# Rotary embedding in halves: the sine product swapped by ScalarE and added by VectorE a step later

**Profile.** One profiled execution on the slowest core, in us unless ns is written; L12 is line 12 of the kernel. 1 busy time (PEld: TensorE's weight loads), 2 busy tenths in 40 slices (PEclk: granted clock), 3 DMA queues, 4 the chain that ended last, 5 costly groups with the idle time before them and its releaser, 6 DMA issues. The chain is left out here.

```text
span 518.5 us, 10044 instructions
## 1 busy us (share of the span) xinstructions
PE 476.3 (92%) x2680; PEld 393.7 (76%) x2680; DVE 440.2 (85%) x1427; ACT 312.8 (60%) x709; POOL 321.6 (62%) x303
## 2 busy tenths in 40 slices
PE   1999999999999989877898999999999989999993
PEld 1788878888888878766676778887888868778871
DVE  6779999999999998876786678888888979799995
ACT  3554544444444444246887677777777766767772
POOL 1221177777777776678166002888888887777773
PEclk9999999999999999997999799999999999999997
DMA  8835999978999811157279776999999999998965
GB/s 261 268 115 188 355 346 323 343 273 304 341 341 338 308 39 40 40 191 253 105 256 339 256 271 239 285 287 283 286 289 286 298 302 306 323 327 306 317 203 164
DMA packets 63816, 134.74 MB, mean 260 GB/s; under 512 B 8208, under 2 KB 22928, under 8 KB 58768
## 3 DMA queue, kind: packets, MB, share of 16 engines
q1 hardware_dynamic: 51984, 116.78, 63.4%
q0 software_dynamic: 11776, 17.32, 13.6%
HBM read 29.82 MB, written 63.09 MB: 179 GB/s over the span
## 5 line engine op out<-in xcount | busy, mean ns | idle before, releaser
L916 POOL DMA_INDIRECT rows_in<-yrow,slots x128 | 126.3, 987 | 48.0 <-issue 36.0
L1453 DVE TENSOR_TENSOR hl<-hf,hh 128x512 fp32r<-128x512 f32 x156 | 110.2, 707 | 9.9 <-ACT hh L879 4.8
L875 ACT ACTIVATE hf<-qp,wst 128x512 f32<-128x512 f32 x104 | 72.2, 694 | 39.8 <-PE qp L502 33.1
L1451 DVE CAST hh<-hf 128x512 fp32r<-128x512 f32 x144 | 66.4, 461 | 19.1 <-ACT hf L875 18.8
L959 POOL DMA_INDIRECT yrow<-rows_out,slots x40 | 42.4, 1060 | 50.2 <-DMA rows_out<-yo 37.9
L975 POOL DMA_INDIRECT xres<-rows_out,slots x32 | 50.7, 1585 | 9.8 <-issue 9.8
L925 POOL TENSOR_TENSOR qrot<-q_c,q_s 128x512 f32<-128x512 f32 x16 | 20.4, 1273 | 52.1 <-DVE q_s L1201 52.1
L762 ACT ACTIVATE yrow<-xres,nb,rs 128x128 f32<-128x128 f32 x64 | 26.4, 482 | 43.2 <-DVE nb L1142 43.2
L500 PE MATMUL qp<-xT_h,wst 128*128 128x512 f32 x104 | 46.1, 444 | 5.3 <-DMA wst<-wres 3.3
L875 ACT ACTIVATE hf<-kvp,wst 128x512 f32<-128x512 f32 x52 | 36.0, 692 | 20.9 <-PE kvp L502 17.1
L861 ACT ACTIVATE yo<-gate_wo,wv 128x128 f32<-128x128 f32 x156 | 44.2, 371 | 1.1 <-PE gate_wo L495 1.1
(11 more groups left out here) (223 smaller groups left out, 1348.6 us busy)
## 6 DMA issues: line engine op xcount, KB each, us to landing
wst<-wres SPq DMA_DIRECT2D x39, 1030.5 KB, 5.4
rows_out<-tail SPq DMA_DIRECT2D x28, 1280.0 KB
xg<-rows_in SPq DMA_DIRECT2D x39, 272.0 KB
rows_out<-yo SPq DMA_DIRECT2D x39, 256.0 KB, 3.0
wraw<-in_w_experts SPq DMA_DIRECT2D x8, 512.0 KB, 4.3
out_x<-xres SPq DMA_DIRECT2D x16, 256.0 KB
rows_in<-tail SPq DMA_DIRECT2D x11, 272.0 KB, 3.1
rows_in<-yrow,slots POOLq DMA_INDIRECT x128, 5.2
```

The lines of the kernel that those rows point to most:

```text
L875: nc.scalar.activation(hf[n % N_H][:], hbank(t, c), ACT.Silu, bias=b_part(wst[t % NBUF], c, 1)).then_inc(s["h_silu"], 1)
L916: nc.gpsimd.indirect_dma_start(rows_in, bass.IndirectOffsetOnAxis(ap=slots[:, f, k, j:j + 1], axis=0), rows_of(f)[:, j, :], None).then_inc ...
L1451: nc.vector.tensor_copy(hh[n % N_H][:], hf[n % N_H][:]).then_inc(s["h_high"], 1)
L1453: nc.vector.tensor_tensor(hl[n % N_H][:], hf[n % N_H][:], hh[n % N_H][:].bitcast(F32), ALU.subtract).then_inc(s["h_low"], 1)
```

**Old kernel.**

| | before |
|---|---|
| median of 3 runs | 520.4 us |
| the profiled execution | 520.29 us, span 518.5 us |
| TensorE (PE) busy | 476.3 us, 92% of the span |
| VectorE (DVE) busy | 440.2 us, 85% |
| ScalarE (ACT) busy | 312.8 us, 60% |
| GpSimd (POOL) busy | 321.6 us, 62% |
| from 110 to 135 us, in the attention: PE / DVE / ACT / POOL busy | 24.59 / 23.59 / 12.06 / 19.12 us of 25 |
| granted TensorE clock from 110 to 135 us | 1.00 |

**Computes.**

```python
def rotate_half(x):
    x1, x2 = jnp.split(x, 2, axis=-1)
    return jnp.concatenate([-x2, x1], axis=-1)
...
    q = q * cos + rotate_half(q) * sin          # q, k: [B, S, H=8, DK=16]
    k = k * cos + rotate_half(k) * sin
    kv = jnp.einsum('bshd,bshe->bhde', k, v)
    ksum, vsum = k.sum(axis=1), v.sum(axis=1)
    num = jnp.einsum('bshd,bhde->bshe', q, kv) * scale + vsum[:, None, :, :]
    den = jnp.einsum('bshd,bhd->bsh', q, ksum) * scale + seq_len
    o = num / den[..., None] + lepe_conv(v, lepe_w, lepe_b)
    x = x + (o.reshape(Bb, Ss, H * DV) * o_gate) @ Wo.T
...
    top_v, top_i = jax.lax.top_k(gate_probs, TOP_K)
    out = sum over experts e of (silu(x @ w1[e] + b1[e]) @ w2[e] + b2[e]) * comb_w[..., e]
```

**Patch.** The features of q and k are permuted (through the weights, the tables and the head mask) so that the first halves of all heads lie on features 0 to 63 and the second halves on 64 to 127. The second projection of q is gone: VectorE multiplies the one projection by a rolled sine table into q_s, ScalarE copies q_s with its two halves of partitions swapped into q_t, and VectorE adds q_c and q_t a step later, after the low part of the value row. For k the two halves are now contiguous columns. The early table's small products move to after the output projection in the step, and their reads by VectorE to after the residual. In the routing, max_index (the places of the top values) comes before the subtraction that shifts the logits.

```diff
-N_PROJ = 5
+N_PROJ = 4
+HALF = P // 2
...
+        q_t = sa("q_t", [P, S])
...
# TensorE
-                    early_table(i)
+                    early_wait(i)
...
                     project(qp[:, 0:512], 0, par, "q_psum")
-                    project(qp[:, 512:1024], 1, par, "qp_psum")
                 if on(i, 4):
                     rank(i - 4)
                 if on(i, 2):
                     leave_attention(i - 2)
+                early_table(i)
...
# ScalarE, at the end of its step
+                if on(i, 0):
+                    after(act, "q_sin", b + 1)
+                    after(act, "q_rot", b)
+                    nc.scalar.copy(q_t[0:HALF, :], q_s[HALF:P, :])
+                    nc.scalar.copy(q_t[HALF:P, :], q_s[0:HALF, :]).then_inc(s["q_turned"], 1)
...
# GpSimd
-                if on(i, 0):
-                    after(pool, "q_sin", b + 1)
-                    after(pool, "num_psum", b - 1)
-                    nc.gpsimd.tensor_tensor(qrot[par][:], q_c[:], q_s[:], ALU.add).then_inc(s["q_rot"], 1)
...
# VectorE, routing
                 link(last, 5)
+                for j in range(n * SUB):
+                    last = nc.vector.max_index(top_at[:, j, :], top8[:, j, :], lgs[:, j, :])
+                link(last, 6)
                 after(dve, "ex_ready", b)
                 nc.vector.tensor_tensor(lg[:, w], lgs[:, w], top8[:, w, 0:1].to_broadcast([P, n * SUB, E]), ALU.subtract
                                         ).then_inc(s["lg_sub"], n)
-                for j in range(n * SUB):
-                    last = nc.vector.max_index(top_at[:, j, :], top8[:, j, :], lgs[:, j, :])
-                link(last, 6)
...
# VectorE, step
                     nc.vector.tensor_tensor(vrow[low, 0:D], kvp[low, 0:D], vrow[low, 0:D].bitcast(F32),
                                             ALU.subtract).then_inc(s["v_low"], 1)
-                    early_read(i)
+                    after(dve, "q_turned", c + 1)
+                    nc.vector.tensor_tensor(qrot[o][:], q_c[:], q_t[:], ALU.add).then_inc(s["q_rot"], 1)
...
-                    after(dve, "qp_psum", b + 1)
-                    nc.vector.tensor_tensor(q_s[:], qp[:, 512:1024], sinT, ALU.mult).then_inc(s["q_sin"], 1)
+                    after(dve, "q_turned", b)
+                    nc.vector.tensor_tensor(q_s[:], qp[:, 0:512], sinT, ALU.mult).then_inc(s["q_sin"], 1)
...
                 if on(i, 2):
                     residual(d)
+                early_read(i)
...
                     def halves(v, t):
-                        return v.rearrange("p j (h t e) -> p j h t e", h=H, t=2)[:, :, :, t, :]
+                        return v[:, :, t * HALF:(t + 1) * HALF]
...
+BY_HALF = np.arange(D).reshape(H, 2, DK // 2).transpose(1, 0, 2).reshape(-1)
...
-        "w_proj": np.concatenate([wq.T, wq[rot].T, wg.T, wk.T, wv.T], axis=1),
+        "w_proj": np.concatenate([wq[BY_HALF].T, wg.T, wk[BY_HALF].T, wv.T], axis=1),
```

More of the change, by code:

```diff
@@ L271, in build @@
             st1_ready st2_ready mv1_ready mv2_ready ve_ready ln_log ln_rs nb_ready xn_ready xnT_psum xnTh_ready xnTl_ready
-            q_psum qp_psum q_sin q_rot kvp_psum k_sin ktok_ready vtok_ready conv_psum g_psum g_saved
+            q_psum q_sin q_turned q_rot kvp_psum k_sin ktok_ready vtok_ready conv_psum g_psum g_saved
             kv_psum vs_psum v_row v_low v_ends ks_masked num_psum rden_ready att_ready a_tr o_ready
@@ L515, in keys_values @@
                     dst = kvp[:, 2 * j * D:2 * (j + 1) * D]
-                    nc.tensor.matmul(dst, xnT_h[par][:, rows], wproj_h[:, 3:5, :], start=True, stop=False)
-                    nc.tensor.matmul(dst, xnT_h[par][:, rows], wproj_l[:, 3:5, :], start=False, stop=False)
-                    last = nc.tensor.matmul(dst, xnT_l[par][:, rows], wproj_h[:, 3:5, :], start=False, stop=True)
+                    nc.tensor.matmul(dst, xnT_h[par][:, rows], wproj_h[:, 2:4, :], start=True, stop=False)
+                    nc.tensor.matmul(dst, xnT_h[par][:, rows], wproj_l[:, 2:4, :], start=False, stop=False)
+                    last = nc.tensor.matmul(dst, xnT_l[par][:, rows], wproj_h[:, 2:4, :], start=False, stop=True)
                 return last
@@ L563, in _, with early_wait @@
             early = KV[:, 2 * D:2 * D + RE]
+            def early_wait(i):
+                if i in (EARLY_AT + 1, EARLY_AT + 3):
+                    pe.wait_ge(s["early_read"], (i - EARLY_AT + 1) // 2)
             def early_table(i):
                 if i == EARLY_AT:
+                    after(pe, "ks_masked", i)
                     after(pe, "rt", (EARLY_FROM - 1) * RT_STEPS + 9)
@@ L570, in early_table @@
                                      start=True, stop=True).then_inc(s["cum_psum_e"], 1)
-                if i == EARLY_AT + 1:
-                    pe.wait_ge(s["early_read"], 1)
                 if i == EARLY_AT + 2:
+                    after(pe, "ks_masked", i)
                     pe.wait_ge(s["touch_e"], 1)
@@ L576, in early_table @@
                 if i == EARLY_AT + 3:
-                    pe.wait_ge(s["early_read"], 2)
+                    after(pe, "ks_masked", i)
                     pe.wait_ge(s["pick_e"], 1)
@@ L581, in early_table @@
                                      ).then_inc(s["table_psum_e"], 1)
-                if i == EARLY_AT + 4:
-                    pe.wait_ge(s["table_e"], 2)
             pe.wait_ge(s["first_in"], 16)
@@ L593, in step @@
                     after(pe, "vtok_ready", c + 1)
-                    nc.tensor.matmul(kvp[:, 0:D], xsum[o][:].to_broadcast([P, P]), wproj[:, 4, :], start=True, stop=True).then_inc(s["vs_psum"], 1)
+                    nc.tensor.matmul(kvp[:, 0:D], xsum[o][:].to_broadcast([P, P]), wproj[:, 3, :], start=True, stop=True).then_inc(s["vs_psum"], 1)
                     after(pe, "ktok_ready", c + 1)
                     after(pe, "ks_masked", c)
-                    early_table(i)
+                    early_wait(i)
                     for j in range(SUB):
@@ L648, in step @@
                         after(pe, "x2_ready", i - 1)
-                    project(GW[:], 2, par, "g_psum")
+                    project(GW[:], 1, par, "g_psum")
                 if on(i, -1):
@@ L933, in step @@
                         to_experts(f, 0, range(SUB - 1, SUB))
-                        to_experts(f, 1, range(SUB - 1))
-                    if on(i, 4):
-                        to_experts(f, 1, range(SUB - 1, SUB))
+                        to_experts(f, 1)
                 elif on(i, 4):
@@ L1165, in split_convolution @@
                 dve.wait_ge(s["late_in"], 16)
-                nc.vector.tensor_tensor(wconv[:], lrows, wproj[:, 4:5, :].to_broadcast([P, TAPS, D]),
+                nc.vector.tensor_tensor(wconv[:], lrows, wproj[:, 3:4, :].to_broadcast([P, TAPS, D]),
                                         ALU.mult).then_inc(s["wsplit"], 1)
@@ L1473, in rope_tables @@
     sign = np.where(np.arange(DK) < DK // 2, -1.0, 1.0).astype(np.float32)
-    cos = np.tile(np.cos(emb).astype(np.float32), (1, H))
-    sin = np.tile(np.sin(emb).astype(np.float32) * sign[None, :], (1, H))
+    cos = np.tile(np.cos(emb).astype(np.float32), (1, H))[:, BY_HALF]
+    sin = np.tile(np.sin(emb).astype(np.float32) * sign[None, :], (1, H))[:, BY_HALF]
     return cos, sin
@@ L1483, in head_masks @@
     each = (head[:, None] == np.arange(H)[None, :]).astype(np.float32)
-    return np.concatenate([full, each], axis=1) * np.float32(DK ** -0.5)
+    return (np.concatenate([full, each], axis=1) * np.float32(DK ** -0.5))[BY_HALF]
 def constants():
@@ L1494, in constants @@
     return {
-        "cos_t": cos.T, "sin_t": sin.T, "head_mask": head_masks(), "ident": np.eye(P, dtype=f),
+        "cos_t": cos.T, "sin_t": np.roll(sin, HALF, axis=1).T, "head_mask": head_masks(), "ident": np.eye(P, dtype=f),
         "tables_k": np.stack([cos, sin]).reshape(2, SUB, P, D).transpose(2, 0, 1, 3),
@@ L1515 @@
     g = {n: np.asarray(v) for n, v in inputs.items()}
-    rot = np.arange(D).reshape(H, 2, DK // 2)[:, ::-1].reshape(-1)
     wq, wk, wv, wg = (g[f"L0_attn_{n}"] for n in ("Wq", "Wk", "Wv", "Wg"))
```

**Estimate beforehand.** VectorE's chain from kvbd to q_s was taken to bound the attention loop. The add's +8.3 us, +0.5 us for first and last steps and -0.5 to -1 us at the start made 528 us, range 519 to 531.

**After the run.** The edit cost 3.2% of the run time.

The changed kernel took 535.2 us (median of 4 runs, 534.5 to 541.4) against 519.8 us of the kernel before on the same chip: a ratio of 1.0316, 95% interval 1.0274 to 1.0359, slower by 15.4 us. The profiled executions have spans of 518.5 and 532.7 us, 14.2 us apart.

What follows compares the result with a forecast made beforehand.

Steps and rivals of the forecast that it cites:

- what bounds the loop: Steady attention steps: between kvbd and the attention product (3.32 us) VectorE sets the pace and TensorE has time to spare.
- the 8.3 us that were charged: 128x512 add in VectorE's chain ahead of q_c: 0.69 us in each of steps 4 to 15, +8.3 us.
- the prediction's way to a faster kernel: If TensorE's own work bounds the loop, three products off the path save 11 us: 509.4 us; chance of faster 0.17.
- the saving on the subtraction of the routing: Places before the shift: lg no longer waits behind max_index (0.90 us); VectorE already waits 0.17 us, so nothing moves.
- ScalarE's swap runs a step ahead ... neither lies on the loop: Attention steps: ScalarE's swap a step ahead and the add no longer on GpSimd are both off the loop.
- The saving of 0.5 to 1 us at the start: Kernel start: smaller projection weights to load and split, -0.5 to -1 us.
- TensorE's longer wait: Beside the VectorE chain: three products taken from TensorE, 0.69 us a step, mostly turn into a longer wait.
- twelve steps of the same price: Steps 4 to 15, which also place tokens: 0.69 us slower in each, +8.3 us.

**Why the prediction was right in direction and too small.**

**The main cause.** The change put a 0.69 us VectorE add between the key-value product and the attention product, the stretch of each step in which TensorE waits for VectorE. It took 535.2 us; with only that add moved ahead of VectorE's wait for the key-value product it took 523.8 us, and with ScalarE's copies also placed behind the halving of the expert weights 518.6 us, level with the kernel before (ratio 0.9982, 0.9949 to 1.0014). Over the kernel before on the same chips that is 15.4, 4.2 and -0.9 us: the add's place cost some 11 us, falls of the clock included, and the copies' place the other 5. Taken in the other order, the copies alone gave 3.7 us (532.6 against 520.9, 11.7 over the kernel before) and the add then 12.6. The prediction had the add. The step of it that failed is the one that put the copies at nothing, and its sum had no term for falls of TensorE's clock.

**Right: what bounds the loop.** The prediction said that VectorE's run of instructions from kvbd (made from the key-value product) to q_s (the product with the sine) sets the start of the attention product, that an add in it costs 0.69 us a step, and that the products taken from TensorE only lengthen its wait. From kvbd to the attention product the time went from 3.32 to 4.05 us, and the wait from 0.21 to 1.61. An add that nobody reads, put at that place in the kernel before, cost 9.2 us (530.1 against 520.9), near the 8.3 us that were charged. Three idle products a step, put back into the changed kernel, did no harm (534.2 us): TensorE's own work doesn't bound the loop, and the prediction's way to a faster kernel, by which those products are worth 11 us, doesn't exist here.

**Right: the saving on the subtraction of the routing moves nothing.** With the places of the top values found first, this subtraction fell from 0.90 to 0.17 us, and VectorE's idle time before kvbd rose from 0.17 to 0.88. But this idle time was the place where the add would have been free, as moving it there showed.

**Wrong: "ScalarE's swap runs a step ahead ... neither lies on the loop".** That holds for the steady steps that had been looked at, not for steps 0 to 4, in which ScalarE also halves expert weights that VectorE splits ahead of kvbd. The two copies, 0.62 us each, ran before the halving; VectorE's wait for it grew from 0.33 to 1.72 us in step 1, and kvbd of the next step came late. With the copies behind the halving and the add already moved, the time fell from 523.8 to 518.6 us: 1.8 us of the profile up to step 1 and 4.3 from step 1 to 4, part of it a fall of the clock at 27 to 30 us that went with it. The saving of 0.5 to 1 us at the start, forecast from the smaller weights, is not shown. With the copies first kvbd of step 1 came at 23.68 to 24.68 us in four profiles, with the copies last at 22.38 and 22.21; but the kernel before, where it came at 23.47, reached it at 22.62 in the run with one more add, which comes only behind that point.

**Not in the sum: falls of TensorE's clock.** The prediction counted TensorE's longer wait as costing nothing. In the changed kernel's profile the granted clock fell to 0.50 in steps 1, 4 and 5. In step 1 TensorE had waited 1.93 us for the value row, which VectorE makes right behind kvbd and which came late behind the halving, and then 1.41 us for q_s. This fall came in all four kernels with the copies ahead of the halving, where the wait for the value row was 1.40 to 2.32 us, also with q_s waited for only 0.61 and 0.62 us in two of them; it came in neither kernel with the copies behind it (0.55 and 0.87 us). So it goes with the copies' place. In steps 4 and 5 the falls followed waits for q_s of 2.22 and 2.16 us. Step 4 to 6 took 32.79 us, and 28.47 and 28.84 us in two runs with the same chain and the clock at 1.00 (the copies alone moved, and the three idle products put back): about 4 us in that execution. What this adds to the median wasn't isolated: the idle products took these two falls away and the loss went from 15.4 to 13.3 us, with intervals that overlap. Nor is it shown that the wait for q_s brings them: one of 2.21 us with the copies last and one of 2.34 us in the kernel before with one more add had no fall. That question stays open.

**Mis-sized: twelve steps of the same price.** Six of them, 6 to 11, paid 4.24 us together, 0.71 each, as charged. The last four got shorter by 0.97 us, since they had been long in the kernel before (up to 14.88 us) and were 13.9 us after. These are the steps with the early table (early_table in the diff), whose small products the change moved to the middle of the step; that this move is the reason was not tried alone. The add has its price there too: put into the kernel before, it made these four steps 3.17 us longer (59.82 against 56.65), so that something else of the change saves about 4 us in them, a term that the prediction doesn't have.

**Sum.** In the two profiles: 0.2 us at the start, 4.9 from step 1 to 4, 5.3 from 4 to 6, 4.2 from 6 to 12, -1.0 from 12 to 16, 0.5 behind: 14.2 us, where 8 were forecast. Steps 6 to 11 came out as priced; what the forecast missed lies in steps 1 to 5, and steps 12 to 15 gave a part of it back.

**What to carry to other kernels.**

Work that is moved to another engine must be placed in that engine's order by what waits behind it: the same add cost 0.7 us a step behind kvbd and nothing in the idle time just ahead of it. Look for steps that differ from the steady one (here the first five, with weights to halve) before calling an engine off the path. And work taken away where an engine waits anyway gives nothing back until what it waits for gets shorter.

**What was not expected of the hardware.**

GpSimd's add for k in the kernel before, of which the first point tells:

```profile
109.22 1.30 POOL L931 TENSOR_TENSOR ktok<-k_c,k_s 128x512 f32<-128x512 f32 x1
```

- In the kernel before, VectorE's subtraction of 32 columns took 0.90 us beside GpSimd's add for k, which had begun 0.46 us earlier; the subtraction, begun at 109.68, ended 0.06 us behind that add. Once max_index stood ahead of it, it ran beside no add and took 0.17. The Trainium skill ("SBUF — State Buffer", "SBUF: two separate sides") says that VectorE and GpSimd share a pair of ports as an exclusive lock, which an operation with two inputs in SBUF needs too, and that whichever starts first has it for its whole instruction; these rows agree.
- With the add given to GpSimd (1.28 us), a VectorE cast of 32 columns took 1.98 us in place of 0.17 and ended 0.06 us behind that add, though by the trace, whose times of GpSimd are rough, it had begun 0.64 us ahead of it. That the cast was blocked to the add's end agrees with the lock; that the one which began first lost doesn't, and stays unexplained. The kernel was no faster (537.9 us).
- TensorE's clock fell to 0.50 inside a stream that was busy but for waits of 1.4 to 2.3 us, in some executions and not in others with waits as long.
- Steps from 16 to the end, the same program in all these kernels, took 294 to 302 us in single executions; that spread is larger than some of the effects looked for.
